# Issuing the mask tiles from ScalarE's DMA queue instead of SyncE's

### What does this kernel compute?

```python
block_mask = mask.reshape(nb, 32, kb, 32).astype(float32).sum(axis=(1, 3)) > 0
w_masked = weight * repeat(repeat(block_mask, 32, axis=0), 32, axis=1)
x = layernorm(x + einsum('bsk,nk->bsn', x, w_masked))      # x: (2, 4096, 4096) float32
w2 = (unpack4(weight_packed) - zero_point) * scale          # 4096 x 4096
x = layernorm(x + einsum('bsi,oi->bso', x, w2) + bias)
```

### What does the change do?

The function `load_mask` moves from SyncE's program to ScalarE's, with its waits and its ring as they were. SyncE issues weights, x, the slices and the output in the order of before with the mask loads taken out. ScalarE issues masks 0 to 7 before its first cast, masks 8 to 10 before its cast 26, and masks 11 to 63 after its last cast.

```diff
         @blk.sync
-            for n in range(8):
-                load_mask(n)
             for n in range(6):
                 load_w(n)
             for c in range(28):
                 load_x(c)
             load_w(6)
             load_w(7)
-            load_mask(8)
-            load_mask(9)
             for c in range(28, C):
                 load_x(c)
-            load_mask(10)
-            load_mask(11)
-            for n in range(8, 12):
+            for n in range(8, 2 * C):
                 load_w(n)
-            for t in range(3, NP):
-                for n in range(4 * t, 4 * t + 4):
-                    load_mask(n)
-                for n in range(4 * t, 4 * t + 4):
-                    load_w(n)
...
         @blk.scalar
             e.dma_start(out=cst[:], in_=t_cst.ap()).then_inc(q_cst, 16)
+            for n in range(8):
+                load_mask(n)
             for c in range(C):
+                if c == 26:
+                    for n in range(8, 11):
+                        load_mask(n)
                 e.wait_ge(q_x[c % XS], 16 * (c // XS + 1))
                 e.copy(xa[:, SC * c: SC * (c + 1)], xland(c)).then_inc(s_xc, 1)
+            for n in range(11, 4 * NP):
+                load_mask(n)
```

More of the change, by code:

```diff
@@ L188, in _ @@
         def _(e):
[L189 to L196, removed]
             def load_w(n):
@@ L495, in _, with load_mask @@
             e.dma_start(out=cst[:], in_=t_cst.ap()).then_inc(q_cst, 16)
+            def load_mask(n):
+                t, j = n // 4, n % 4
+                r0 = 256 * t + 128 * (j // 2)
+                if n >= 3:
+                    e.wait_ge(s_red, n - 2)
+                e.dma_start(out=mring[:, 2048 * (n % 3): 2048 * (n % 3 + 1)],
+                            in_=t_mask.ap()[r0: r0 + 128, 2048 * (j % 2): 2048 * (j % 2 + 1)]
+                            ).then_inc(q_m[n % 3], 16)
+            for n in range(8):
+                load_mask(n)
             for c in range(C):
+                if c == 26:
+                    for n in range(8, 11):
+                        load_mask(n)
                 e.wait_ge(q_x[c % XS], 16 * (c // XS + 1))
                 e.copy(xa[:, SC * c: SC * (c + 1)], xland(c)).then_inc(s_xc, 1)
+            for n in range(11, 4 * NP):
+                load_mask(n)
             def tree_cast(ob):
```

### Where does the old version spend its time?

One profiled execution on the slowest core, in us unless ns is written; L12 is line 12 of the kernel. 1 busy time (PEld: TensorE's weight loads), 2 busy tenths in 40 slices (PEclk: granted clock), 3 DMA queues, 4 the chain that ended last, 5 costly groups with the idle time before them and its releaser, 6 DMA issues.

```text
span 1023.9 us, 11948 instructions; the slowest of 8 cores (1015.2 to 1023.9 us)
## 1 busy us (share of the span) xinstructions
PE 928.5 (91%) x4639; PEld 435.9 (43%) x4688; DVE 658.7 (64%) x715; ACT 74.3 (7%) x81; POOL 4.6 (0%) x12
## 2 busy tenths in 40 slices
PE   0077699999999999999997999999999999999994
PEld 0033244444444444444454554444444444444442
DVE  4700577777777777787555757576665658685664
ACT  0065100000000000000000100000000000011212
POOL 0000000000000000000000000000000000000000
PEclk9999799999999999999998999999999999999997
DMA  8999988888888899888823411204140311204334
GB/s 261 325 335 328 344 257 293 302 299 306 301 291 306 296 317 326 295 296 301 178 67 37 43 31 17 27 32 42 31 42 31 37 36 11 32 31 165 165 132 197
DMA packets 30151, 183.33 MB, mean 179 GB/s; under 512 B 3344, under 2 KB 3472, under 8 KB 10640
## 3 DMA queue, kind: packets, MB, share of 16 engines
q1 hardware_dynamic: 28800, 174.08, 49.7%
q0 software_dynamic: 1152, 8.39, 8.3%
q10 hardware_dynamic: 144, 0.10, 0.1%
HBM read 190.94 MB, written 16.78 MB: 203 GB/s over the span
## 4 chain that ended last, share of the span: by engine, by line
PE 80%; DMA 14%; DVE 3%; issue 1%; ACT 1%; SPq 1%; DVEq 0%; ACTq 0%; POOLq 0%
PE ps L624 42%; PE ps L600 34%; DMA h<-xT 5%; DMA mring<-maskn 5%; DMA wring<-wt 2%; DMA mring<-pk 2%; PE ps L629 1%; DVE crbf L276 1%; PE ps L635 1%; PE ps L580 1%; DVE wbf L301 1%; PE ps L564 1%; ACT xa L499 1%; SPq L201 0%; ACT wbf L531 0%
## 5 line engine op out<-in xcount | busy, mean ns | idle before, releaser
L600 PE MATMUL ps<-xa,wbf 128*128 128x512 bf16 x1756 | 386.6, 379 | 1.9
L600 PEld LDWEIGHTS ps<-xa,wbf 128*128 128x128 bf16 x1792 | 173.9, 98 | 206.8
L624 PE MATMUL ps<-mring,h 128*128 128x512 fp8e3 x768 | 189.2, 381 | 6.1 <-DVE wbf L404 6.1
L276 DVE TENSOR_REDUCE crbf<-mring 128x64 bf16<-128x2048 int32 x64 | 145.9, 2284 | 55.0 <-DMA mring<-maskn 54.9
L624 PE MATMUL ps<-wring,h 128*128 128x512 fp8e3 x768 | 172.6, 379 | 0.0
L301 DVE TENSOR_TENSOR wbf<-wring,ps 128x2048 bf16<-128x2048 f32 x62 | 140.4, 2284 | 45.1 <-DMA wring<-wt 25.3
L394 DVE SCALAR_TENSOR_TENSOR wbf<-ps,wring 128x512 f32<-128x512 f32 x64 | 44.2, 690 | 114.1 <-PE ps L624 98.6
L624 PE MATMUL ps<-wbf,h 128*128 128x512 fp8e3 x512 | 114.7, 379 | 0.0
L624 PEld LDWEIGHTS ps<-mring,h 128*128 128x128 bf16 x768 | 74.4, 98 | 90.8 <-issue 6.9
L624 PEld LDWEIGHTS ps<-wring,h 128*128 128x128 bf16 x768 | 74.4, 98 | 88.6
L580 PE MATMUL ps<-xa,wbf 128*128 128x512 bf16 x189 | 47.9, 415 | 30.0 <-ACT xa L499 29.8
(11 more groups left out here) (54 smaller groups left out, 245.9 us busy)
## 6 DMA issues: line engine op xcount, KB each, us to landing
mring<-maskn SPq DMA_DIRECT2D x64, 1024.0 KB, 10.9
wring<-wt SPq DMA_DIRECT2D x64, 1024.0 KB, 11.5
h<-xT SPq DMA_DIRECT2D x32, 512.0 KB, 8.5
out<-wbf SPq DMA_DIRECT2D x16, 1024.0 KB, 5.8
mring<-pk POOLq DMA_DIRECT2D x8, 1024.0 KB, 12.7
wring<-scr SPq DMA_DIRECT2D x8, 256.0 KB, 3.0
wring<-bir SPq DMA_DIRECT2D x8, 256.0 KB, 3.5
wbf<-zpr SPq DMA_DIRECT2D x8, 256.0 KB, 3.9
```

The costliest lines, as they stand in the source:

```text
L276: e.tensor_reduce(crbf[:, o: o + 64], src, AX.X, ALU.add).then_inc(s_red, 1)
L600: mm = e.matmul(ps[k % 6][:, :], wcols(v, c), xa[:, SC * c + HW * hf: SC * c + HW * (hf + 1)], start=(ci == 0), stop=(ci == C - 1))
L624: mm = e.matmul(ps[n % 3][:, :], hw, qf[ob % 3][:, qo: qo + HW], start=(c == 0), stop=(c == C - 1))
```

### How fast was the old version?

| | |
|---|---|
| time, median of 3 runs | 1027.64 us (1026.33 to 1028.24) |
| profiled execution: time, span of the slowest core | 1025.6 us, 1023.9 us |
| spans of the eight cores | 1015.2 to 1023.9 us |
| TensorE matmuls busy | 928.5 us (91%), 4639 instructions |
| VectorE busy | 658.7 us (64%) |
| ScalarE busy | 74.3 us (7%) |
| SyncE's queue | 174.08 MB, 28800 packets, 49.7% of the 16 DMA engines' span |
| ScalarE's queue | 0.10 MB, 144 packets, 0.1% |

### Faster or slower?

The kernel now needs 1.4% more time.

The kernel with the change takes 1041.95 us (median of 4 runs, 1040.49 to 1043.59), the kernel before in the same comparison 1027.44 us (1026.33 to 1028.24). The ratio is 1.0143, with a 95% interval of 1.0127 to 1.0159: 14.5 us slower. The direction was forecast, the size was not: 1034.5 us had been predicted and 1041 us was the upper end of the range.

The account below looks back on a forecast made before the run. The prediction took loads to bound the first 120 us and TensorE the rest of the first layer. It summed 5 (start) + 3 (last x tiles) - 1 (looser order) = 7 us slower, 1034.5 us, range 1027 to 1041.

Parts of the forecast that it names:

- The start: First loads: mask 7 lands near 41 us instead of 33, x is issued at about 50.5 us, 5 us later.
- the engines would run partly dry: Before x is issued: load engines partly idle meanwhile; the 5 us are not won back in the load-bound x stage.
- The last x tiles: x tiles 28 to 31: three masks from the other queue compete, tile 31 ends behind 9 MB instead of 8, 3 us more.
- The equal split: x tiles 28 to 31: both queues get equal shares of the rate, the condition for the 3 us.
- The step that failed: From about 120 us to the first layer's end: TensorE sets the pace; looser ordering can win only some 1 us.
- The gain of 1 us: From about 120 us to the first layer's end: looser ordering of masks and weights wins TensorE's idle rest, some 1 us.
- The forecast of faster: First 50 us at 331 instead of 293 GB/s, x tiles 28 to 31 ahead of masks: -7 us, some 1021 us; faster 0.14.

### Why was the prediction right in direction and short by half?

**The main cause.** While loads set the pace, one queue delivers tile after tile in the order in which SyncE issues them, and that order is the order of need. With masks on a second queue the sixteen load engines serve both queues by turns, and in the load-bound stretch hardly more is moved in all. So mask tiles that are needed later take half of the rate from weight tiles, and two thirds from x tiles, that are needed next; and further on, weight tiles that used to be issued behind a mask tile now go ahead of it. The transfer records of the kernel after show it (own sums by queue and transfer size over windows of the slowest core, with the records' end aligned to the span's, good to about 1 us, which moves a share by up to 27 GB/s; in steps of 2 us from 10 to 20 us the two queues stay within 6 GB/s of each other):

```
window, us     SyncE's queue                ScalarE's queue
 12 to 22      152 GB/s (weights, 8 KB)     172 GB/s (masks, 8 KB)
114 to 122     108 GB/s (x, 4 KB),          222 GB/s (masks, 8 KB)
                 6 GB/s (8 KB)
kernel before, 114 to 122: 311 (8 KB) + 18 (4 KB) = 329 GB/s, all on SyncE's queue
```

This costs twice. With only the first eight masks on the second queue the kernel is 7.9 us slower than before; with only the other fifty-six, 6.2 us. The product of the two ratios is 1.0137, against 1.0143 for the whole change. That it is the queue and not only the time of issue was shown by a kernel in which ScalarE issued the later masks no earlier than SyncE had issued them, and the first weight tile was held until mask 7 could leave: it was still 6.5 us slower than the kernel before, with weight tile 6 multiplied at 110.95 us on the slowest core, against 97 to 101 us on the cores before. Some 3 us of the delay came at the start, where mask 7 from its own queue was not ahead of the first weight tiles; the rest came from masks 8 and 9 overtaking x and weight tiles that had been issued ahead of them or with them. The Trainium skill states the mechanism, in the page "DMA: Bandwidth & Descriptors", section "Queues, rings and completion order": an engine round-robins, packet by packet, between the queues it has work for. The rates above agree with it: 172 to 152 for transfers of one size, 222 to 108 where one queue's are twice the other's. The same page's section "Issuing engines are not separate DMA queues" says that loads started on several engines interleave on the same 16 engines; the totals here agree, 336 GB/s with two queues and 329 with one.

**The start: right mechanism, size a little small.** The prediction said that mask 7 would become the last of the first eleven tiles (eight masks, three weights) and no longer the eighth, that a reduction and three multiplies would then stand before the first x load, and that x would be issued at about 50.5 us. It was issued at 50.60. From there it counted 5 us; the first cast was 6.4 us late on the slowest core (7.7 on the median), because the load engines stood nearly idle from 40 to 50 us (share 0.25, 80 GB/s) and the x tiles had to wait for three weight tiles just issued. The remark that the engines would run partly dry was right, but no term was put in for it.

**The last x tiles: right in size by a part that was wrong.** For the last four x tiles, which wait behind two weight tiles while three masks come from the other queue, the prediction counted 3 us by equal shares of both queues. The fourth output block, the first on resident x, lost 9.0 - 6.4 = 2.6 us more on the slowest core (3.6 by the medians). That the number came out was luck, because the shares were not equal: x got 108 of 336 GB/s, a third. The equal split was the assumption that failed, and it hid how much one mask costs the x tiles: issuing mask 11 about 5 us earlier put the start of the fourth block back by 3.0 us (median of the cores, 128.8 to 131.8; 0.7 of it was there at the first cast).

**The step that failed.** The prediction said that from about 120 us on TensorE sets the pace and that the looser order can only win there, some 1 us. It cost 6.1 us between the start of the fourth block and the end of the first layer. TensorE stopped for 5.6 us before the sums for the third block mask and ran its next eight matmuls in 3.57 us in place of 1.89, at the lower granted clock (0.50, where the kernel before had no stop). The steady stretch (300 to 400 us) was read correctly, but it was taken to begin at 120 us, where TensorE's busy time does not show how little margin the tiles had: in the kernel before, the DMA engines were full again (share 1.04 and 1.02) from 135 to 145 us. The prediction did not follow mask 11 at all. With the change it leaves ScalarE's program only after the last cast, at 126.2 us, behind weight tiles 8 to 10 that had left at 102.9, 111.9 and 117.9 (before: mask 11 at 108.05 and the weights behind it). It takes 12.56 us to land, and its reduction, the sums, the block mask and the multiply for the fifth block all follow it. Issued before cast 28, mask 11 no longer stopped TensorE, but only 2.4 us of the 14.5 came back, since the last x tile then came late.

**The gain of 1 us** that looser order was to bring did not show between 300 and 400 us: TensorE was busy 99.45 us of 100 before and 99.50 after. It shows elsewhere on the slowest core: the stop and the slower matmuls make 5.6 + 1.7 = 7.3 us, and the layer fell back by only 6.1. In the kernel before, TensorE had waited there twice for a mask, for 0.63 and 1.04 us, and neither wait is in the kernel after:

```profile
155.22 0.19 PE L545 MATMUL ps<-cst_s,crbf 128*128 128x8 bf16 x2 [0.63 <-DVE crbf L276]
```

That these waits are the whole of the difference is not shown. A further 1.7 us was lost behind the first layer, 1.0 us of it in TensorE's one long wait of the second layer (7.1 us in place of 6.1), behind the load of packed weights, which this study did not look into.

**The forecast of faster** needed the second queue to fill gaps in the first 50 us. The first 25 us moved 277 GB/s in place of 259, a small part of what it needed, and it came to nothing, since what arrived early were weights that could not be used before mask 7.

### What carries over to other kernels?

Where the load engines are at their limit, one queue in order of need is a schedule; a second queue gives that order up and gains no rate. Before moving loads to another queue, list for the load-bound stretch what is needed next and what would now share the engines with it, and weigh the shares by the size of the transfers. A stretch counts as bound by the compute engine only from where the loads are ahead of it again, and not from where its work has become continuous. Here the matmuls were continuous from about 120 us on in the kernel before, but in six of the ten kernels with masks on a second queue TensorE stopped on the slowest core for 4.1 to 5.6 us behind that point, and in three of the six the stop ended only between 160 and 166 us.

### What did the runs show of the hardware?

- Two queues on the same load engines shared the rate evenly for transfers of 8 KB on both (152 and 172 GB/s), and about 1 to 2 for 4 KB against 8 KB (108 and 222), with the total about as of one queue (336 against 329 GB/s).
- After a stop of 5.6 us TensorE's granted clock was 0.50 (1.2 GHz) for its next eight matmuls, which took 3.57 us; without a stop the same eight took 1.89 us. After a stop of 4.5 us, at the fourth block mask of the kernel with masks 12 to 63 on ScalarE's queue, the next eight took 3.16 us.
- A mask tile issued at 126.19 us, with weight tiles ahead on the other queue and nothing ahead on its own, landed 12.56 us later; the median of all masks in that kernel is 8.7 us. Its first bytes moved about 5 us after the issue, by the same sums; what held them is open.
